# Head roots of two chunks moved from GpSimd's power operation to ScalarE's logarithm and exponential

### What does this kernel compute?

```python
h = _L0_tok_ref(...)                     # state-space scan of x, (16, 192, 512)
h = h + _L0_attn_ref(_layernorm(h), ...) # gated delta rule, 16 heads of 32 values
h = h + _L0_ffn_ref(_layernorm(h), ...)  # fp4 weights, SiLU gate, 1408 wide, RMS

# the end of _L0_attn_ref, where the change acts; o is (B, T, H, DV), DV = 32:
eps = jnp.finfo(o.dtype).eps
o = o * jax.lax.rsqrt(jnp.mean(o * o, axis=-1, keepdims=True) + eps)
o = o * jax.nn.silu(g_out.reshape(Bm, Tm, H, DV))
return o.reshape(Bm, Tm, VAL_DIM) @ o_w.T
```

### What does the change do?

GpSimd's list loses `output(0)` and `output(1)`. ScalarE's list gains `output(0, 1)` right behind `output(0, 0)`, and `output(1, 1)` behind `decays(2, 0)`, which is four pieces behind `output(1, 0)`. The piece itself, shared with chunk 2, is not changed.

```diff
@@ pool_order
             root(0, 0)
             root(1, 0)
-            output(0)
             root(0, 1)
             root(2, 0)
-            output(1)
             root(1, 1)
@@ act_order
             norms(1)
             recur(0, 3)
             output(0, 0)
+            output(0, 1)
             opened(1)
             decays(1, 0)
...
             output(1, 0)
             take_(2, 0)
             taken(2, 0)
             decays(2, 0)
+            output(1, 1)
             keys(2)
             norms(2)
```

### What did one profiled run look like?

The page is one execution under the profiler, slowest core; times in us unless marked ns, Lnnn a source line. Parts: engine busy times, 40 slices in busy tenths (PEclk is TensorE's granted clock), DMA queues, the critical chain, the costliest instruction groups (busy, mean ns, idle before and its releaser), DMA issues. The chain is left out here.

```text
span 295.4 us, 9024 instructions; the slowest of 8 cores (292.8 to 295.4 us)
## 1 busy us (share of the span) xinstructions
PE 204.0 (69%) x3760; PEld 169.0 (57%) x3760; DVE 210.5 (71%) x519; ACT 130.7 (44%) x298; POOL 31.0 (10%) x54
## 2 busy tenths in 40 slices
PE   0000010029998299566959999999999999999991
PEld 0000010029978198446549988586598778588870
DVE  5899999999969897999897997748698114310101
ACT  2804716744289924743454334246952015220112
POOL 0035293010000100004011000040110000100000
PEclk9999999999999869756886999999999999999998
DMA  7799000200120000012000003200001000000001
GB/s 151 177 279 243 16 0 0 82 1 0 24 33 2 3 0 3 4 56 58 0 6 0 2 27 85 60 4 0 3 11 29 2 4 6 0 18 20 2 0 36
DMA packets 7257, 10.70 MB, mean 36 GB/s; under 512 B 2224, under 2 KB 4016, under 8 KB 7216
## 3 DMA queue, kind: packets, MB, share of 16 engines
q1 hardware_dynamic: 7120, 10.02, 13.4%
q10 hardware_dynamic: 96, 0.10, 0.1%
HBM read 9.32 MB, written 0.79 MB: 34 GB/s over the span
## 5 line engine op out<-in xcount | busy, mean ns | idle before, releaser
L1851 PEld LDWEIGHTS ps<-x2T_sg,wgu 128*128 128x128 f32 x528 | 63.9, 197 | 7.1 <-issue 4.8
L1851 PE MATMUL ps<-x2T_sg,wgu 128*128 128x128 f32 x528 | 67.0, 283 | 0.7 <-ACT x2T_sg L1781 0.7
L1866 PE MATMUL ps<-tab 128*32 128x32 f32 x384 | 5.4, 217 | 49.9 <-DVE tab L1134 49.9
L1866 PEld LDWEIGHTS ps<-tab 128*32 128x32 f32 x384 | 4.7, 129 | 50.5 <-DVE tab L1134 50.0
L2038 PE MATMUL ps<-wdn,hid 128*128 128x512 f32 x66 | 33.1, 602 | 0.0
L1510 ACT ACT_TABLE_LOAD x25 | 32.1, 1283 | 1.2 <-PEq L2050 0.7
L1851 PE MATMUL ps<-xT,wqkv 128*128 128x128 f32 x192 | 29.4, 319 | 2.5 <-ACT xT L1622 2.5
L1851 PEld LDWEIGHTS ps<-xT,wqkv 128*128 128x128 f32 x192 | 28.0, 231 | 4.1 <-ACT xT L1622 3.0
L1392 DVE TENSOR_TENSOR hid<-x2T_sg,ps 128x256 f32<-128x256 f32 (+1 forms) x18 | 7.0, 391 | 27.4 <-ACT x2T_sg L1790 27.4
L1790 ACT ACTIVATE x2T_sg<-ps 128x256 f32<-128x256 f32 (+1 forms) x18 | 6.6, 365 | 39.5 <-PE ps L1851 39.5
L1479 POOL TENSOR_TENSOR stat<-stat,consts 128x1 f32<-128x1 f32 x6 | 3.3, 557 | 113.8 <-DVE stat L1190 113.8
(11 more groups left out here) (253 smaller groups left out, 432.4 us busy)
## 6 DMA issues: line engine op xcount, KB each, us to landing
wqkv<-in_wqkv SPq DMA_DIRECT2D x1, 2048.0 KB, 10.6
code<-in_dnp SPq DMA_DIRECT2D x5, 256.0 KB, 3.3
code<-in_gup SPq DMA_DIRECT2D x6, 192.0 KB, 3.7
wg<-in_wg SPq DMA_DIRECT2D x1, 1024.0 KB, 16.9
wo<-in_wo SPq DMA_DIRECT2D x1, 1024.0 KB, 7.9
out<-htok SPq DMA_DIRECT2D x21, 32.0 KB, 1.7
x2T_sg<-in_gus SPq DMA_DIRECT2D x24, 24.0 KB, 3.1
drdi<-in_dns SPq DMA_DIRECT2D x3, 128.0 KB, 3.8
```

Source lines behind the costliest of these rows:

```text
L1851: i = pe.matmul(dst, left(k), right(k), start=(k == 0), stop=(k == n - 1))
L1866: i = pe.matmul(out_[:, col:col + NB], left, right, start=True, stop=True)
```

### How long did it take before?

| what | us |
|---|---|
| time, median of 3 runs | 297.87 (297.64 to 298.01) |
| the profiled execution, own time and span | 297.24, span 295.4 (core 2) |
| spans of the eight cores | 292.8 to 295.4 |
| busy: TensorE, weight loads, VectorE, ScalarE, GpSimd | 204.0, 169.0, 210.5, 130.7, 31.0 |
| chain that ended last | TensorE 21% of the span; ScalarE, VectorE and "issue" 0% each |
| TensorE's waits from 201.5 us on, as the trace marks them | 0.59 before the transposes L1846 at 210.20 (for ScalarE's `xm`), 0.60 before L1969 at 227.63 (for VectorE) |
| ScalarE's table loads | 25, 1.28 each |
| granted TensorE clock, mean of a core | 0.938 to 0.944 |

### What was predicted before the run?

The prediction took TensorE to bound the kernel where the change matters; 0 for chunk 0, 2.0 us idle and 0.5 us later summed to +2.5 us, 300.4 us, range 299.3 to 302.2.

### Did it help?

Change in run time: +0.77%.

| what | before | after |
|---|---|---|
| time, median, us | 297.94 (6 runs) | 300.67 (6 runs) |
| ratio of the times, 95% interval | 1 | 1.0077 (1.005 to 1.0104) |
| profiled execution, own time and span, us | 297.24, 295.4 | 300.23, 298.0 |
| spans of the eight cores, us | 292.8 to 295.4 | 294.8 to 298.0 |
| granted TensorE clock, mean of a core | 0.938 to 0.944 | 0.941 to 0.946 |

The change made the kernel slower by 0.77%, which is 2.3 us (1.5 to 3.1). One of the six runs after was disturbed; without it the median is 300.23 us, and the ratio goes by that.

A forecast was written before the change was run, and what follows sets the result against it.

The forecast's parts named there:

- Chunk 0 gives nothing: At chunk 0's root: VectorE comes to it from other work with no marked wait, so an earlier root adds 0.
- Chunk 1's root 2.6 us late: On ScalarE behind the exponential of decays(2, 0): root ready near 201.1 us, VectorE starts multiplying by it 2.6 us late.
- No further table load: On ScalarE: table loads stay at 25, since both new places lie where the logarithm's set is loaded.
- TensorE idle 2.0 us at the output product, the rest later: At chunk 1's gated tile: 0.7 us of slack, then TensorE idle about 2.0 us; 0.5 us more added later.
- the remaining half microsecond: At the transposes, where TensorE already waited 0.59 us: the rest of the lateness up to 2.6 likely added, +0.5 us.
- Nothing later absorbs it: After the transposes: nothing idles enough to absorb the delay, as the second marked wait hangs on the same delayed chain.
- way to no loss: In chunk 2: later waits have hidden slack, TensorE runs its feed-forward pieces through, only 0.3 us stays, 298.2 us.
- A clock that falls behind the new idle stretch: On TensorE after the new idle stretch: a falling clock would add to the loss; not in the sum.
- The half-busy slices with 0.5 to 0.8: Slices with half-busy TensorE, where it was granted a clock of 0.5 to 0.8; cited for the possible clock fall.

### Why was the prediction right, and which terms were off?

The main cause: chunk 1's root was placed in ScalarE's list behind the exponential of chunk 2's decays, which made VectorE's multiplication by it 2.33 us late. Chunk 2's convolution taps, which its later steps need, stood behind that multiplication in VectorE's list, so that the end came 2.26 us later. With the same two activations put directly behind the square of chunk 1's answers, the step that feeds the root, the kernel took 298.19 us (ratio 1.001, 0.9994 to 1.0025), and with GpSimd's root held back by a wait, ScalarE untouched, it took 300.37 us (ratio 1.008, 1.0056 to 1.0105), where the changed kernel had 1.0077.

**Direction and size.** The forecast was +2.5 us, 300.4 us. Measured was, by the ratio of the times, 2.3 us more than before (1.5 to 3.1). The traces, counted from the start of chunk 1's square to VectorE's last instruction, give +2.26.

**Chunk 0 gives nothing: right.** The reason given was that VectorE came to that root from other work, 0.49 us after GpSimd had it ready (139.69 against 139.20). With chunk 0's root alone moved the kernel took 298.1 us, ratio 1.0006 (0.9991 to 1.0021). In the changed kernel that root was ready 1.90 us after the start of its square (136.55 against 134.65), where GpSimd had taken 4.97 (139.20 against 134.23), and VectorE came to it 5.46 us after that start in both.

**Chunk 1's root 2.6 us late: right in mechanism, 0.3 too large.** Counted from the square the lateness was 2.33. The forecast let the root's logarithm (L1765) begin after the decays' exponential had ended, and added 0.1 us, an allowance, for each hand-over. In the trace the logarithm began at 200.49, when the decays' exponential (200.21 + 0.38) was still running, and the exponential of the root (L1767) began at 200.81, 0.02 us behind the logarithm's end. The durations themselves, 0.30 and 0.21, are those read from chunk 2 in the kernel before (0.31, 0.22). The Trainium skill ("ScalarE: Activation LUTs", What ACT_TABLE_LOAD costs) gives activations of N columns as 186 ns + 0.833 N with immediate operands, some 93 more for a pointer operand, and an overlap of about 93 ns of neighbours. An estimate from that page of the Trainium skill, for 16 columns, is 0.29 us for the logarithm, whose bias is a pointer, and 0.20 us for the exponential. The trace has 0.30 and 0.21, and the overlap of 0.1 us at the logarithm's start.

**No further table load: right.** The page of the changed kernel has 25 as before. The same page of the Trainium skill says, under Table sets: the hidden batching unit, that logarithm and exponential share one set; the trace agrees, with no load between the root's logarithm and its exponential. Under What ACT_TABLE_LOAD costs it gives a switch of sets as 1283 ns for the load plus about 1380 for a drain. The 1283 are in the trace; a drain isn't: from the end of ScalarE's first taps of chunk 2 (197.62 + 1.28 = 198.90) to the start of the decays' exponential (200.21) it took 1.31 us with the load in it, and the measured 1.31 is what counts here.

**TensorE idle 2.0 us at the output product, the rest later: right in sum, but not the path that carries it.** The product came 1.65 us later, with 1.50 marked as idle, and the transposes of the second layernorm 2.25 later. The forecast took TensorE's stall at the product for the main loss, and expected the remaining half microsecond in a longer wait before those transposes, 0.59 us before the change. That wait stayed as it was (0.58). Of the 0.60 us that TensorE lost between the two, 0.45 came earlier, at the product for the norms of chunk 2's keys (L1921): it started 4.77 us behind the output product instead of 4.32, and 0.10 us after ScalarE had squared the keys for it (207.38 + 0.63 = 208.01, L1658). With the two activations put between ScalarE's copy and its first taps of chunk 2, the root was 0.75 us late and the kernel took 298.78 us (ratio 1.0026, 1.0008 to 1.0043); the output product moved by 0.07 us and the end still by 0.74. So the loss goes past the output product: late root, late convolution taps on VectorE, late SiLU of the keys on ScalarE, and then an unbroken 4.6 us of ScalarE up to the second layernorm, for which TensorE waits. In the changed kernel the last step that the layernorm needs from the output product, on GpSimd, ended at 209.76 + 0.27 = 210.03, and ScalarE began the layernorm at 211.34.

**Nothing later absorbs it: right.** The forecast's way to no loss, 298.2 us, needed hidden slack in chunk 2. In the changed kernel 2.26 of 2.33 us of lateness reached the end, and with the root 0.75 us late, 0.74 of 0.75. TensorE's two waits of 0.6 us hang on the shifted chain and stayed as large as they were (0.58 and 0.62 us, against 0.59 and 0.60).

**A clock that falls behind the new idle stretch: didn't come.** These are stretches of the changed kernel, the first with the stall at the output product in it (us: busy of PE, PEld, DVE, ACT, POOL with instructions, granted clock, DMA share, GB/s):

```profile
201.45:214.50 13.05, 10.74 (x167) 6.16 (x165) 9.64 (x27) 8.57 (x15) 0.81 (x2) 1.00 0.00 0
214.50:224.50 10.00, 10.00 (x111) 8.88 (x106) 9.32 (x32) 6.66 (x15) 0.80 (x2) 1.00 0.05 13
```

By the records TensorE is idle for 2.3 of the first 13.05 us and is granted 1.00, the 2.4 GHz level, in it and behind it. The half-busy slices with 0.5 to 0.8 that the forecast pointed to (from about 118 to 155 us before the change) had TensorE busy for five to six tenths of 7.4 us, and were no measure for one stall of 1.5 us.

### What carries over to other kernels?

Moving a small piece to a faster engine is priced by when that engine's list gets to it, not by how long it takes there: 0.5 us of work replaced 3.1 us and the result still came 2.3 us later, while three pieces earlier in the same list it cost nothing. Before a move, find in the trace when the input is ready, what the new engine does then, and who waits for the result. Here VectorE already waited 0.19 us for the root, and chunk 2's taps queue behind it: 0.75 us more cost 0.74, 2.33 us more cost 2.26. It doesn't hold the other way: the root multiplied 0.28 us earlier gained nothing, as ScalarE then waited 0.38 us for a TensorE product that stands behind the output product. Slack of the obvious consumer is not slack of the chain: look at what else stands behind the waiting instruction in its own engine's list.

### What did the runs show of the hardware beyond the forecast?

- Neighbouring activations overlapped on ScalarE: the root's logarithm began 0.10 us before the recorded end of the activation ahead of it (200.49 against 200.59), and the exponential that depends on the logarithm began 0.02 us behind the logarithm's end (200.81 against 200.49 + 0.30).
- A new idle stretch of 1.5 us on TensorE, between busy stretches, left the granted clock at 1.00 (201.45 to 224.50 us of the changed kernel).
- The root of 128 x 16 values took GpSimd 0.20 us for the scale and 2.91 us for the power operation, and ScalarE 0.30 us for the logarithm and 0.21 us for the exponential with the table set loaded.
